# Normalised 1x1 convolution on eight cores: zero matmuls, metered loads, and the order of work where image 0 gives way to image 1

### What does this kernel compute?

```python
def _L0_conv_ref(x, ...):                      # x here is _gn(x)
    pooled = jnp.mean(x, axis=(2, 3))
    h = relu(((pooled @ fc_w.T) - abn_m) * (abn_g / sqrt(abn_v + EPS)) + abn_b)
    ch_att = sigmoid(h @ ch_w.T + ch_b)
    fl_att = sigmoid(h @ fl_w.T + fl_b)
    kn_att = softmax(h @ kn_w.T + kn_b, axis=1)
    agg_w = einsum('bk,koc->boc', kn_att, weight)      # weight: 4 x 512 x 512
    y = einsum('bchw,boc->bohw', x * ch_att[:, :, None, None], agg_w) * fl_att[:, :, None, None]
    return batch_norm(y)                               # bn_m, bn_v, bn_g, bn_b

x = x + _L0_conv_ref(_gn(x), ...)    # x: 32 x 512 x 56 x 56 f32, _gn: 32 groups of 16 channels
```

### What does the change do?

The matmuls over zeros and their tile are gone. Chunks 7 and 8 are loaded as before; the loads of chunks 9 to 13 wait until 1, 2, 4, 5 and 7 products are finished. For image 1, `weight_hi` moves from behind eviction (5, 2) to behind eviction (6, 0), so that x_hi of chunk 7 comes before it, and `weight_lo` from (5, 3) to behind `split` at (6, 1), so that x_lo of chunk 7 comes before it. The statistics of chunks 14, 15 and 16 move from (5, 2), (6, 2), (6, 3) to (6, 2), (6, 3) and (0, 0) of image 1.

```diff
-        zeros = sb("zeros", [P, P], f16)
...
-            for f in range(CHUNKS, RING):
+            load(CHUNKS)
+            load(CHUNKS + 1)
+            for f, products in enumerate((1, 2, 4, 5, 7), CHUNKS + 2):
+
+                sp.wait_ge(mm_done, products)
                 load(f)
...
(scalar engine)
-                at = ({"guess": (3, 3), "exp": (4, 2), "mix": (4, 2), "split": (5, 2)} if b == 0 else
+                at = ({"guess": (3, 3), "exp": (4, 2), "mix": (4, 2), "split": (6, 0)} if b == 0 else
...
(vector engine)
-            step(nc.vector.memset(zeros[:, :], 0.0))
...
                     when = {(0, 0): near + 1, (0, 2): near + 2, (1, 0): near + 3, (2, 2): near + 4, (2, 3): near + 5,
-                            (3, 2): near + 6, (5, 2): far, (6, 2): far + 1, (6, 3): far + 2}
+                            (3, 2): near + 6, (6, 2): far, (6, 3): far + 1}
                 else:
                     when = {(0, 2): near + 3, (0, 3): near + 4, (1, 0): near + 5, (1, 3): near + 6,
                             (2, 2): far, (4, 0): far + 1, (6, 2): far + 2}
+                    if b == 1:
+                        when[(0, 0)] = near + 2
...
-                       "att": (4, 3), "mix": [(4, 3), (5, 0), (5, 1)], "split": (5, 3)} if b == 0 else
+                       "att": (4, 3), "mix": [(4, 3), (5, 0), (5, 1)], "split": (6, 1)} if b == 0 else
...
(tensor engine: pace and its calls in high, weight_low and low are gone)
-            PACED = 48
-            paced = [0]
-
-            def pace(bank, weights):
-
-                if paced[0] < PACED:
-                    paced[0] += 1
-                    nc.tensor.matmul(bank[:, 0:P], weights, zeros[:, :], start=False, stop=False)
...
                     nc.tensor.matmul(bank(f, o), whi[:, 0, o, t], hi_of(f)[:, t], start=(t == 0), stop=False)
-                    pace(bank(f, o), whi[:, 0, o, t])
```

More of the change, by code:

```diff
@@ L1013, in weight_low @@
                     nc.tensor.matmul(bank(f, o), wlo[:, 0, o, t], hi_of(f)[:, t], start=False, stop=False)
-                    pace(bank(f, o), wlo[:, 0, o, t])
             def low(f, o):
@@ L1019, in low @@
                     ins = nc.tensor.matmul(bank(f, o), whi[:, 0, o, t], lo_of(f)[:, t], start=False, stop=(t == CT - 1))
-                    if t < CT - 1:
-                        pace(bank(f, o), whi[:, 0, o, t])
                 ins.then_inc(mm_done, 1)
```

### What does the profiler show before the change?

How to read it: one execution, slowest core, us unless ns; L and a number is a source line. 1 busy time by engine, 2 the same in 40 slices (tenths; PEclk the granted TensorE clock), 3 DMA queues, 4 the chain that set the end, 5 groups by cost and what they waited for, 6 DMA issues and landing times.

```text
span 305.2 us, 4105 instructions; the slowest of 8 cores (303.4 to 305.2 us)
## 1 busy us (share of the span) xinstructions
PE 271.4 (89%) x1472; PEld 143.1 (47%) x1472; DVE 213.6 (70%) x341; ACT 222.7 (73%) x311; POOL 169.3 (55%) x124
## 2 busy tenths in 40 slices
PE   0005699999999979999999999999999999999996
PEld 0003455555555535555555555555555555555554
DVE  2788785899988999975999869647798332222202
ACT  1001887899689399888795999778995998777730
POOL 0200000099857858864469787656399776565440
DMA  7999999817556767766643573811312333333314
GB/s 175 310 328 312 273 312 295 286 73 262 158 152 216 232 240 241 243 242 241 208 155 120 198 247 81 318 58 66 120 37 85 120 120 122 120 121 122 121 71 172
DMA packets 33045, 56.26 MB, mean 184 GB/s; under 512 B 1280, under 2 KB 31488, under 8 KB 33024
## 3 DMA queue, kind: packets, MB, share of 16 engines
q1 hardware_dynamic: 33024, 55.99, 56.0%
HBM read 30.29 MB, written 25.69 MB: 183 GB/s over the span
## 4 chain that ended last, share of the span: by engine, by line
PE 66%; DVE 9%; ACT 9%; SPq 7%; DMA 4%; issue 4%; ACTq 0%; DVEq 0%
PE product L978 10%; PE product L983 10%; PE product L987 9%; PE product L963 9%; PE product L962 9%; PE product L964 9%; DMA weight<-wt 4%; SPq L275 3%; ACT y L330 3%; SPq L281 3%; ACT x_norm L311 3%; DVE x_lo L679 3%; DVE mixed_weight L653 2%; PE product L1007 2%; PE product L1038 1%
## 5 line engine op out<-in xcount | busy, mean ns | idle before, releaser
L902 POOL TENSOR_TENSOR x_ring<-x_ring,y 128x448 f32<-128x448 f32 x108 | 166.1, 1557 | 102.2 <-ACT y L330 101.9
L330 ACT ACTIVATE y<-product,out_bias,out_scale 128x448 f32<-128x448 f32 x108 | 77.0, 717 | 23.8 <-PE product L964 16.3
L679 DVE TENSOR_TENSOR x_lo<-x_norm,x_hi 128x1792 f16<-128x1792 f32 x27 | 60.9, 2254 | 44.3 <-ACT x_hi L321 44.3
L311 ACT ACTIVATE x_norm<-x_ring,norm_bias,norm_scale 128x448 f32<-128x448 f32 x108 | 80.6, 752 | 0.0
L963 PE MATMUL product<-x_lo,w_hi 128*128 128x448 f16 x200 | 70.5, 352 | 0.0
L964 PE MATMUL product<-x_hi,w_lo 128*128 128x448 f16 x200 | 70.5, 352 | 0.0
L962 PE MATMUL product<-x_hi,w_hi 128*128 128x448 f16 x200 | 70.5, 352 | 0.0
L479 DVE BATCH_NORM_STATS2 chunk_stats<-x_ring 128x6 f32<-128x448 f32 x84 | 45.4, 610 | 1.8 <-DMA x_ring<-x 1.7
L321 ACT ACTIVATE x_hi<-x_norm 128x1792 f16<-128x1792 f32 x26 | 44.1, 1697 | 0.8
L978 PE MATMUL product<-x_hi,w_hi 128*128 128x448 f16 x200 | 41.9, 353 | 1.8 <-ACT x_hi L321 1.8
L983 PE MATMUL product<-x_hi,w_lo 128*128 128x448 f16 x200 | 41.9, 352 | 0.0
(11 more groups left out here) (122 smaller groups left out, 206.1 us busy)
## 6 DMA issues: line engine op xcount, KB each, us to landing
out<-x_ring SPq DMA_DIRECT2D x27, 896.0 KB, 4.3
x_ring<-x SPq DMA_DIRECT2D x21, 896.0 KB, 6.1
x_ring<-x SPq DMA_DIRECT2D x11, 448.0 KB, 10.7
weight<-wt SPq DMA_DIRECT2D x8, 512.0 KB, 12.1
x_ring<-x SPq DMA_DIRECT2D x6, 224.0 KB, 12.3
out<-x_ring SPq DMA_DIRECT2D x3, 224.0 KB, 2.0
params<-par SPq DMA_DIRECT2D x1, 326.0 KB, 13.8
out<-x_ring SPq DMA_DIRECT2D x2, 112.0 KB, 1.7
```

The costliest lines, as they stand in the source:

```text
L311: ins = nc.scalar.activation(xn[:, f % 2, t], ring(f)[:, t], ACT.Identity, bias=nbias[:, b % 2, t:t + 1], scale=nscale[:, b % 2, t:t + 1])
L330: nc.scalar.activation(y[:, f % 2, t], acc[k % BANKS][:, 0:COLS], ACT.Identity, bias=obias[:, t:t + 1], scale=oscale[:, f // CHUNKS % 2, t ...
L679: nc.vector.tensor_tensor(lo_of(f), norm_of(f), hi_of(f), ALU.subtract).then_inc(lo_ready, 1)
L902: nc.gpsimd.tensor_tensor(ring(f)[:, t], ring(f)[:, t], y[:, f % 2, t], ALU.add).then_inc(add_done, 1)
```

### What were the times without the change?

| | before |
|---|---|
| median of 3 runs | 306.46 us (306.09 to 306.69) |
| profiled execution, own time | 306.97 us |
| its span (slowest core) | 305.2 us |
| spans of the 8 cores | 303.4 to 305.2 us |
| granted TensorE clock | 1.000 (0.999 on one core) |
| TensorE busy | 271.4 us (89%) |
| VectorE, ScalarE, GpSimd busy | 213.6, 222.7, 169.3 us |
| TensorE idle, 38 to 112 us, as waits | 1.8 us, once, for x_hi |
| w_hi of image 1 (4 activations) | 104.91 to 107.47 us |

### What happened to the run time?

Change in run time: +9.4%.

The changed kernel took 335.46 us (median of 6 runs, 333.18 to 336.86). The kernel before took 306.09 to 307.32 us in four of the six runs that stand against it and 334.14 and 335.16 us in the other two; the ratio is 1.094, 95% interval 1.088 to 1.100. The ratio leaves the two long runs of before out, while all six of the changed kernel are long, for a reason that before's two probably share.

The account below looks back on a forecast made before the run. TensorE was taken as the bound from the first product at 40.5 us to the end. 2.5 + 1.85 - 0.3 - 1.1 = 2.95 us saved; predicted 303.4 us, range 301.8 to 305.5.

Parts of the forecast that it names:

- What leaves TensorE's order before that, or closes that gap, shortens the end: From the first product at 40.5 us to the end, TensorE is the bound, with one real gap, 1.85 us.
- The strongest way to a slower end: Late loads hit first stores, image 1 statistics wait, mix some 5 us later: about 307.5 us; slower by over 0.2%: 0.06.
- The 48 zero matmuls: Each zero matmul holds the next product back by 0.05 us, so 48 cost 2.4 to 2.6 us; 2.5 was summed.
- 0.3 us of new waiting: Allowance for TensorE running ahead of VectorE and ScalarE without zero matmuls; most of their work moves forward too.
- the 1.85 us wait for x_hi: At the image border, x_hi of chunk 7 made ahead of w_hi is ready before chunk 6 ends: 1.85 us go.
- 1.1 us for w_lo: New border wait behind x_lo: 2.7 us with VectorE as late as before, about 0.7 if mix moves; 1.1 taken.
- The mix did move forward: Before w_lo at the border: if the mix, over at 104.87, moves forward by 2 us, about 0.7 us wait remains.
- a w_lo piece: Four w_lo pieces at the border, taken as 0.9 us each, follow x_lo of 2.0 to 2.95 us.
- The metered loads: Loads land well before their statistics are due and stores begin only later; counted as nothing.

### Why was the prediction wrong?

The forecast was 303.4 us, 301.8 to 305.5, faster; measured were 335.46 us. The main cause of that time is the granted TensorE clock: in each of the six runs two to four of the four core pairs (0 and 1, 2 and 3, 4 and 5, 6 and 7) were slowed by a stretch at 0.81 of full clock, by their spans and mean clocks 19 pairs of 24, and in the traced run that stretch lasted about 158 us. Cores with it took 326.8 to 331.4 us, a core of the same execution at full clock 302.9 us. TensorE was full in it; nothing waited. That this is the lost time is shown; what sets it off is not.

In what follows a pair counts as fallen when one of its cores took over 320 us. The change has three parts: the zero matmuls go, five loads are metered (they wait for products), and at the border between images 0 and 1 x_hi and x_lo are made ahead of w_hi and w_lo, with the statistics of three chunks moved along (the border order).

Step by step:

- "What leaves TensorE's order before that, or closes that gap, shortens the end, if the makers of its operands keep up" (the gap is the wait for x_hi at the border): this is the step that failed. It took the granted clock for a constant, since the trace of before showed 1.000, and the sum had no term for it. The strongest way to a slower end that was named, late loads, was another one.
- What brings the 0.81 clock is settled only in part. On one chip the kernel before had 5 of 28 core pairs fallen, the new border order alone 16 of 24, and metering the loads alone 2 of 16. On a second chip the border order with real matmuls put into TensorE's waits had 0 of 16, where the kernel before had 9 of 28; but with w_lo left ahead of x_lo, and 2.2 us of such waits left empty, only 1 of 16 fell there. And on a fourth the whole change, with its waits empty, had 0 of 16, and the kernel before 14 of 28. So neither the kernel nor the chip decides alone, and as each chip was met once, chip and occasion cannot be told apart. The 9% of the first measurement is no property of the change alone. The role of the zero matmuls' loss stays open: without them two traced pairs fell at 46 us, and in the changed kernel's first trace one, but 7 of 16 pairs against 5 of 28 do not separate.
- The 48 zero matmuls were put at 2.4 to 2.6 us, less 0.3 us of new waiting: right. Taken out alone they gave 2.1 us on cores whose clock did not fall to 0.81 (303.8 to 301.7), and 2.5 us on those at full clock throughout (303.8 to 301.3).
- At the border the 1.85 us wait for x_hi was to go, and 1.1 us for w_lo to come: the wait for x_hi went, but 2.9 us came. The mix did move forward, by 2.3 us on core 4 (over at 101.39, 103.68 before). Mis-sized was a w_lo piece: taken as 0.9 us, it was 1.62 us on every core that waited. The 0.9 was a mean of three pieces of 0.73 us and one of 1.62 us, the one beside a GpSimd add; in the changed kernel GpSimd adds beside all four. The border order alone therefore cost 2.9 us on cores without 0.81 (303.8 to 306.7), about half of that through the lower clock, 0.50, that followed the thin stretch on most of them (305.3 us on those that stayed at 1.00).
- The metered loads were counted as nothing, as they would land in time and stores begin only later: wrong by 1.7 us (303.8 to 305.5 with them alone). Their collision with the first stores, which the prediction named as a risk, did come, but it struck image 2 and not image 1: from the issue of the first store to the load that waits for it 5.8 to 8.7 us went by, and 3.9 to 4.2 us in the kernel before. So image 2's data and statistics come late, and near 148 us TensorE waits up to 2.4 us for the pooled sums.

The terms of the sum, 2.95 us off the 306.46 of before, give 303.5 us; 303.4 was stated. The three measured terms, -2.1 + 2.9 + 1.7, give +2.5 us in place of it. They do not quite add up: on the fourth chip, where none of its pairs fell, the cores of the whole change took 306.7 us in the median, and those of the kernel before that did not fall 304.9, 1.8 us less. The 9 of 32 cores that stayed at full clock throughout were faster than before's (303.5 against 304.8), but the slowest core sets the time: in the traced run it took 311.3 us, with waits of 2.9 us at the border and 3.7 us near 148 us and a spell at 0.50 behind each. So even with no core at 0.81 the change did not pay: there it took 309.4 to 313.1 us, and the kernel before, in its runs without such a core on the other chips, 306.1 to 309.1 us.

The Trainium skill, TensorE: Matmul & The Clock Gate, section "Seeing it yourself" of Part 1, describes a peak-current limiter that takes a whole die to 13/16 of the clock once three of its cores run dense matmuls, and holds it while the load lasts. The level agrees, 0.81 in every fall. The rest differs here, and the measurement decides: cores 2 and 3 fell while 0 and 1 of their die did not, pairs fell at 47 and at 121 us, and each came back after some 158 us under the same load. By that rule every run of before would have been at 0.81; of its core pairs on the four chips, 28 of 112 were.

### What carries over to other kernels?

Where all cores run dense matmuls, read the granted clock of every core in every run before a difference of per cents is put down to an edit, and repeat on another chip: here the sign of the change's ratio turned between two measurements (1.094 and 0.931), and both ratios count stretches at 0.81 more than work. The cores that did not fall are the better yardstick (1.8 us slower with the change on the chip where both kernels ran and the change had no fall).

A wait that is moved is not a wait removed; price the moved instruction with what runs beside it in its new place, piece by piece: a mean of 0.90 us hid 0.73 us without a GpSimd add and 1.62 us beside one. Several short waits of TensorE close together can cost more than their sum, through the clock; real matmuls put into them kept it at 1.00 on every core in the four runs of one kernel. In the whole change they did so at the border, but the wait near 148 us still took some cores to 0.50.

### What did the runs show of the hardware that was not expected?

- The 0.81 clock comes to pairs of cores (0 and 1, 2 and 3, 4 and 5, 6 and 7), at the same time in both to within 0.3 us, and lasted 158 to 165 us in every traced fall (46.7 to 204.6 us, 121.5 to 280.2 us, 121.8 to 287.0 us). The traced falls came either 6 to 8 us behind the start of the first product or 6 to 12 us behind the last of the waits at the border. Not every fall is of that length: in runs without a trace some cores took 347.9 to 357.4 us, at a mean clock of 0.83 to 0.85, and one pair 310.4 and 312.8 us, at 0.97.
- The same binary of the kernel before had 0, 5, 9 and 14 of 28 pairs fallen on four chips.
- The lower clock, 0.50, followed thin stretches of TensorE at the border on some cores and not on others with the same waits of 2.9 us: in the changed kernel's first trace cores 2, 3 and 5 had it, cores 0, 1 and 4 did not. Core 5, with it and without the 0.81, took 306.5 us, core 4, with neither, 302.9 us.
